# Attention rows moved and divided by transfers instead of transposes, and a reordered stretch between attention and experts

**Profile.** The page is one execution under the profiler, slowest core; times in us unless marked ns, Lnnn a source line. Parts: engine busy times, 40 slices in busy tenths (PEclk is TensorE's granted clock), DMA queues, the critical chain, the costliest instruction groups (busy, mean ns, idle before and its releaser), DMA issues.

```text
span 1729.8 us, 56146 instructions
## 1 busy us (share of the span) xinstructions
PE 1588.0 (92%) x24740; PEld 873.7 (51%) x24740; DVE 1245.4 (72%) x2768; ACT 1045.9 (60%) x1936; POOL 330.3 (19%) x625
## 2 busy tenths in 40 slices
PE   5699999999999999999999999999999951899997
PEld 3336445555545554555455455545555421567665
DVE  3288888888888888988889899898989318222211
ACT  3127777776777777777777687777877830222221
POOL 5002000220222013112201220031001010243432
PEclk8659999999999999999999999999999975799999
DMA  6940110020002002222210020012000021153531
GB/s 131 142 84 3 45 33 21 3 52 9 21 3 64 3 5 49 49 37 36 54 22 3 14 53 20 3 33 51 3 15 15 2 100 47 28 142 78 139 81 22
DMA packets 58924, 74.13 MB, mean 43 GB/s; under 512 B 8554, under 2 KB 51441, under 8 KB 58546
## 3 DMA queue, kind: packets, MB, share of 16 engines
q1 hardware_dynamic: 52536, 62.15, 15.5%
q0 software_dynamic: 6144, 8.39, 2.7%
HBM read 50.47 MB, written 19.66 MB: 41 GB/s over the span
## 4 chain that ended last, share of the span: by engine, by line
PE 76%; DVE 14%; issue 3%; ACT 2%; DMA 2%; POOL 1%; SPq 1%; DVEq 0%; POOLq 0%
PE ps L844 17%; PE ps L872 17%; PE ps L893 17%; DVE max_of_chunks L1414 11%; PE ps L1108 7%; PE ps L1127 6%; PE ps L709 6%; ACT probs_or_context L1212 2%; DMA query_stack<-max_rows 1%; PE ps L729 1%; PE ps L750 1%; PE ps L911 1%; SPq L427 1%; PE ps L918 1%; DVE ln_stats L1338 1%
## 5 line engine op out<-in xcount | busy, mean ns | idle before, releaser
L1414 DVE TENSOR_REDUCE max_of_chunks<-ps 128x1 f32<-128x401 f32 x2048 | 1042.5, 568 | 172.4 <-PE ps L844 162.8
L1212 ACT ACTIVATE probs_or_context<-ps 128x512 f32<-128x512 f32 (+1 forms) x1664 | 923.5, 597 | 315.9 <-PE ps L872 306.5
L844 PE MATMUL ps<-key_stack,query_stack 96*32 96x401 bf16 x8192 | 746.3, 343 | 29.9 <-DVE max_of_chunks L1414 15.7
L872 PE MATMUL ps<-query_stack,key_stack 99*32 99x512 bf16 x6528 | 652.1, 382 | 10.5 <-DMA query_stack<-max_rows 5.5
L893 PE MATMUL ps<-probs_or_context,values_and_ones 128*32 128x256 f32 x6656 | 519.0, 380 | 3.3 <-ACT probs_or_context L1212 3.0
L844 PEld LDWEIGHTS ps<-key_stack,query_stack 96*32 96x32 bf16 x8192 | 244.3, 97 | 257.7 <-DVE max_of_chunks L1414 108.7
L872 PEld LDWEIGHTS ps<-query_stack,key_stack 99*32 99x32 bf16 x6528 | 193.5, 97 | 189.7 <-ACT probs_or_context L1212 34.8
L893 PEld LDWEIGHTS ps<-probs_or_context,values_and_ones 128*32 128x32 f32 x6656 | 202.8, 110 | 129.9 <-ACT probs_or_context L1212 51.5
L619 POOL TENSOR_TENSOR max_parts<-zero_column,max_work 128x16 bf16<-128x16 f32 x32 | 7.0, 218 | 845.7 <-DVE max_work L1420 845.7
L1108 PE MATMUL ps<-query_stack,key_stack 128*128 128x512 f32 x256 | 115.7, 607 | 0.7 <-ACT query_stack L1298 0.7
L1303 ACT ACTIVATE key_stack<-ps,bias_columns 128x512 f32<-128x512 f32 x64 | 44.0, 687 | 118.9 <-PE ps L1108 118.9
(11 more groups left out here) (167 smaller groups left out, 799.0 us busy)
## 6 DMA issues: line engine op xcount, KB each, us to landing
key_stack<-in_L_ffn_W_dram SPq DMA_DIRECT2D x16, 1024.0 KB, 8.3
query_stack<-q_parts_scratch SPq DMA_DIRECT2D x48, 256.0 KB, 4.3
key_stack<-k_parts_scratch SPq DMA_DIRECT2D x48, 200.1 KB, 5.0
q_parts_scratch<-parts SPq DMA_DIRECT2D x24, 256.0 KB, 2.9
k_parts_scratch<-key_stack SPq DMA_DIRECT2D x2, 1200.8 KB, 10.9
k_parts_scratch<-parts SPq DMA_DIRECT2D x9, 256.0 KB, 3.1
out_dram<-x_resident SPq DMA_DIRECT2D x4, 512.0 KB, 3.1
normed_tokens_scratch<-x_normed SPq DMA_DIRECT2D x4, 512.0 KB, 4.4
```

Of the source, the lines that this page charges most:

```text
L844: ins = pe.matmul(ps[c0:c0 + COLS, bank, 0:MC], Qs[0:MAXROW, q0 + c0:q0 + c0 + COLS], ks[0:MAXROW, h, m0:m0 + MC], start=True, stop=True, ...
L872: ins = pe.matmul(ps[c0:c1, SCB + bank, :], ks[0:ROWS, h, kt * P + c0:kt * P + c1], Qs[0:ROWS, q0:q0 + 512], start=True, stop=True, tile_p ...
L1212: act.activation(probs[0:r, par, j, :], ps[0:r, SCB + bank_of(4 * kt + j)[0], :], ACT.Exp, scale=SCALE).then_inc(s_exp, 1)
L1414: dve.tensor_reduce(mpart[:, u % 2, n // 4, n % 4:n % 4 + 1], ps[:, bank_of(n)[0], 0:MC], AX.X, ALU.max).then_inc(s_mx, 1)
```

**Starting point.**

| what | value |
| --- | --- |
| time, median of 3 | 1729.76 us (1727.5 to 1731.28) |
| time of the profiled execution | 1731.54 us, span 1729.8 us |
| TensorE busy | 1588.0 us (92%) |
| VectorE busy | 1245.4 us (72%) |
| ScalarE busy | 1045.9 us (60%) |
| GpSimd busy | 330.3 us (19%) |
| chain that ended last, by engine | PE 76%, DVE 14%, issue 3%, ACT 2%, DMA 2%, POOL 1% |
| VectorE's row maxima in that chain (L1414) | 11% |

**Computes.**

```python
x = x + attn0(layernorm(x), ctx)       # 16 heads of 16, softmax over 1601 context rows
x = x + moe0(layernorm(x))             # top-1 of 8 experts, capacity 100, one shared matrix
x = x + attn1(layernorm(x), ctx)       # as attn0, other weights
x = x + moe1(layernorm(x))             # each of 8 experts picks its best 512 tokens, W1, gelu, W2

def attn(query, ctx):
    q, k, v = query @ Wq + bq, ctx @ Wk + bk, ctx @ Wv + bv        # split into 16 heads
    out = softmax(q @ k.T * 16 ** -0.5) @ v
    return out @ Wo + bo
```

**Change tried.** Inside the loop the turns and turns back are gone. SyncE moves the four sum rows of a unit into a tile of 128 partitions and 16 columns, VectorE inverts that tile, SyncE stores it to DRAM and reads it back spread over the rows, and moves the attention rows straight to where the projection reads them. GpSimd multiplies the two, for two units at once. Only the last unit is still turned by TensorE. The loads of the next queries (`stack_q`) and of the second layer's keys (`stack_k`) are cut into parts and issued between these transfers. Behind the loop the projections and turns have a PSUM bank each, the last layer norm is VectorE's instead of GpSimd's, and the values of the slot lists are made expert by expert.

```diff
+    d_scr = nc.dram_tensor("inverse_sums_scratch", [4, 512], F32, kind="Internal").ap()
...
-        otok = sb("attn_tokens", [P, 4, C])
+        oden = sb("inverse_sums_spread", [P, 512])
+        dcol = sb("sums_in_columns", [P, 16])
+        otok = rest[:, :, :].rearrange("p c (t q) -> p (c t) q", t=2)
         oT = sb("attn_normed_T", [P, NC, 512])
-        rden = sb("denominators", [P, 4, 4])
...
-            def stack_q(vb, apart=True):
+            def stack_q(vb, r0, r1, apart=True):
 
                 b = vb % QB
                 q0 = (vb & 1) * (H * 512)
-                for r, part in enumerate(QPART):
+                for r in range(r0, r1):
+                    part = QPART[r]
...
+            def move_attn(u):
+
+                vb, g = u // G, u % G
+                sp.wait_ge(s_osb, u + 1)
+                for j in range(4):
+                    sp.dma_start(dcol[32 * j:32 * (j + 1), :],
+                                 osb[32 * j + HD:32 * j + HD + 1, :].rearrange("a (n q) -> a n q", q=16)).then_inc(s_dcol, 16)
+                if g == 0 and vb > 0:
+                    sp.wait_ge(s_pj, 2 * vb)
+                p0 = g % 2 * 64
+                for j in range(4):
+                    sp.dma_start(oT[p0 + HD * j:p0 + HD * (j + 1), g // 2, :], osb[32 * j:32 * j + HD, :]).then_inc(s_omove, 16)
+
+            def store_sums(u):
+                sp.wait_ge(s_dinv, u + 1)
+                if u > 0:
+                    sp.wait_ge(s_omove, 80 * u + 64)
+                sp.dma_start(d_scr.rearrange("j (n q) -> (j n) q", q=16), dcol[:, :]).then_inc(s_dst, 16)
+
+            def spread_sums(u):
+
+                g = u % G
+                sp.wait_ge(s_dst, 16 * (u + 1))
+                if g % 2 == 0 and u > 0:
+                    sp.wait_ge(s_on, u // 2)
+                p0 = g % 2 * 64
+                sp.dma_start(oden[p0:p0 + 64, :], d_scr.unsqueeze(1).broadcast_to([4, HD, 512])).then_inc(s_omove, 16)
...
+                loads = g == 2 and vb + 1 < NB
+                keys = u - 1 - FIRST_SWAP if FIRST_SWAP < u - 1 < FIRST_SWAP + G else None
+                if u > 0:
+                    move_attn(u - 1)
+                if keys is not None:
+                    stack_k(1, keys, 2, 4)
+                if loads:
+                    stack_q(vb + 1, 2, 3)
+                if u > 0:
+                    store_sums(u - 1)
+                if loads:
+                    stack_q(vb + 1, 3, 4)
+                if u > 0:
+                    spread_sums(u - 1)
+                if loads:
+                    stack_q(vb + 1, 4, 6)
+                if keys is not None:
+                    stack_k(1, keys, 4, 6)
...
+                if g == 1 and vb + 1 < NB:
+                    stack_q(vb + 1, 0, 2)
...
+            def divide(u):
+
+                pool.wait_ge(s_omove, 80 * (u + 1))
+                c = u % G // 2
+                pool.tensor_tensor(oT[:, c, :], oT[:, c, :], oden[:, :], ALU.mult).then_inc(s_on, 1)
...
+                if g % 2 == 0 and u > 0:
+                    divide(u - 1)
+                if u == NU - 1:
+
+                    pool.wait_ge(s_omove, 80 * u)
+                    pool.tensor_tensor(oT[0:64, 1, :], oT[0:64, 1, :], oden[0:64, :], ALU.mult).then_inc(s_on, 1)
...
-            norm("f", NB - 1)
...
-            def turn_attn():
-                take_misc()
-                pe.wait_ge(s_osb, osbT_seen.next())
-                for t in range(4):
-                    ins = pe.transpose(ps[:, MISC, t * P:(t + 1) * P], osb[:, t * P:(t + 1) * P], ident[:, :])
-                ins.then_inc(s_oTmm, 1)
-                leave_misc(s_on, norm_seen)
-
-            def turn_back(c):
-                take_misc()
-                for t in range(4):
-                    ins = pe.transpose(ps[:, MISC, t * P:(t + 1) * P], otok[:, t, c * P:(c + 1) * P], ident[:, :])
-                ins.then_inc(s_o2, 1)
-                leave_misc(s_oT, oTc_seen)
-
-            def project_out(vb, i):
-                take_misc()
+            def project_out(vb, i, bank=MISC):
+                if bank == MISC:
+                    take_misc()
+                pe.wait_ge(s_on, 2 * vb)
                 if vb == QB + 1 and i == 0:
                     pe.wait_ge(s_wo2, 16)
                 for t in range(2 * i, 2 * i + 2):
                     for kc in range(NC):
-                        ins = product(ps[:, MISC, (t % 2) * C:(t % 2 + 1) * C], oT[:, kc, t * P:(t + 1) * P],
+                        ins = product(ps[:, bank, (t % 2) * C:(t % 2 + 1) * C], oT[:, kc, t * P:(t + 1) * P],
                                       wo[:, kc, :], start=(kc == 0), stop=(kc == NC - 1))
...
-                    if kt == 1 and u > 0:
-                        turn_attn()
                     if g == 0 and vb > 0:
-                        if kt in (4, 5):
-                            turn_back(kt - 4)
...
-            turn_attn()
-            turn_back(0)
-            turn_back(1)
-            project_out(NB, 0)
-            project_out(NB, 1)
-            turn_tokens("f", NB - 1, 0)
-            pe.wait_ge(s_xa, 2 * NB)
-            turn_tokens("f", NB - 1, 1, bank=PVB)
+            take_misc()
+            pe.wait_ge(s_osb, NU)
+            for t in range(4):
+                ins = pe.transpose(ps[:, MISC, t * P:(t + 1) * P], osb[:, t * P:(t + 1) * P], ident[:, :])
+            ins.then_inc(s_oTmm, 1)
+            pe.wait_ge(s_otok, 1)
+            for t in range(4):
+                ins = pe.transpose(ps[:, SCB, t * P:(t + 1) * P], otok[:, t, P:2 * P], ident[:, :])
+            ins.then_inc(s_o2, 1)
+            pe.wait_ge(s_oT, 1)
+            pe.wait_ge(s_mx, 64 * NU)
+            project_out(NB, 0, bank=0)
+            project_out(NB, 1, bank=1)
+            pe.wait_ge(s_osb, NU)
+            turn_tokens("f", NB - 1, 0, bank=2, first=True)
+            turn_tokens("f", NB - 1, 1, bank=PVB, first=True)
...
-            pe.wait_ge(s_rsel, 1)
-
             def slot_sums(e, half, bank):
-
+                pe.wait_ge(s_rsel, e + 1)
...
-                    if g == 0 and vb > 0 and kt in (5, 6):
-                        copy_attn_T(kt - 5)
...
-            copy_attn_T(0)
-            copy_attn_T(1)
+            act.wait_ge(s_o2, 1)
+            act.activation(oT[64:P, 1, :], ps[64:P, SCB, :], ACT.Copy).then_inc(s_oT, 1)
             act.wait_ge(s_sg, QB - 1)
             act.activation(sg[:, 0:512 * (QB - 1)], sg[:, 0:512 * (QB - 1)], ACT.Sigmoid).then_inc(s_sig, 1)
-            copy_tokens_T(1, 0)
+            copy_tokens_T(1, 0, bank=2)
...
+            def copy_attn(u):
                 dve.wait_ge(s_pv, pv_seen.next(KT))
+                if u > 0:
+                    dve.wait_ge(s_dcol, 64 * u)
+                    dve.wait_ge(s_omove, 80 * u)
                 dve.tensor_copy(osb[:, :], ps[:, PVB, :]).then_inc(s_osb, 1)
 
-            def divide(g):
-                dve.wait_ge(s_oTmm, oTmm.next())
-                turned = ps[:, MISC, :].rearrange("p (t j d) -> p t j d", t=4, j=4)
-                link(dve.reciprocal(rden[:, :, :], turned[:, :, :, HD]))
-                dve.tensor_tensor(otok[:, :, g * 4 * HD:(g + 1) * 4 * HD].rearrange("p t (j d) -> p t j d", j=4),
-                                  turned[:, :, :, 0:HD], rden[:, :, :].unsqueeze(3).broadcast_to([P, 4, 4, HD]),
-                                  ALU.mult).then_inc(s_on, 1)
+            def invert(u):
+                dve.wait_ge(s_dcol, 64 * (u + 1))
+                dve.reciprocal(dcol[:, :], dcol[:, :]).then_inc(s_dinv, 1)
...
-                                copy_attn()
+                                copy_attn(u - 1)
                         if place == 4:
                             if kt == 2 and u > 0:
-                                divide((g - 1) % G)
+                                invert(u - 1)
...
-            copy_attn()
-            divide(G - 1)
-            add_attn(NB - 1, 0)
-            add_attn(NB - 1, 1)
-            dve.wait_ge(s_xa, 2 * NB)
-            stats("f", NB - 1, 0, 4)
-            variance("f", NB - 1)
-
-
+            copy_attn(NU - 1)
+            dve.wait_ge(s_oTmm, 1)
+            turned = ps[:, MISC, :].rearrange("p (t j d) -> p t j d", t=4, j=4)
+            sums = dcol[:, :].rearrange("p (t j) -> p t j", t=4)
+            dve.wait_ge(s_dst, 16 * (NU - 1))
+            link(dve.reciprocal(sums, turned[:, :, :, HD]))
+            dve.tensor_tensor(otok[:, :, 192:256].rearrange("p t (j d) -> p t j d", j=4), turned[:, :, :, 0:HD],
+                              sums.unsqueeze(3).broadcast_to([P, 4, 4, HD]), ALU.mult).then_inc(s_otok, 1)
             prefix_, digit_, cand_ = thr[:, 0:1], thr[:, 1:2], thr[:, 2:3]
             link(dve.memset(prefix_, 0))
             link(dve.tensor_copy(cand_, jtab[:, 0:1]))
+            for i in range(2):
+                add_attn(NB - 1, i, bank=i)
+                dve.wait_ge(s_xa, 2 * NB - 1 + i)
+                stats("f", NB - 1, 2 * i, 2 * i + 2)
+            variance("f", NB - 1)
+
+
```

(122 more changed lines are left out.)

**Outcome.** Run time went down by 2.4%.

The changed kernel takes 1688.06 us (median of 4; 1685.61 to 1689.96) against 1730.52 us before, a ratio of 0.9759 with a 95% interval of 0.9745 to 0.9773: 42 us less.

What follows compares the result with a forecast made beforehand. The prediction took TensorE to set the loop's pace, with VectorE close behind. It summed 25 + 3 - 3 + 8 + 5 = 38 us saved, hence 1692 us, range 1678 to 1714.

Steps and rivals of the forecast that it cites:

- TensorE's turns: Attention loop: removing the transposes of attention rows frees 30 us of TensorE on the path, counted as 25 us saved.
- VectorE's division and the waits on it: Attention loop: VectorE loses its division, about 0.4 us a unit, and TensorE short waits for it; 3 us saved.
- new waits: Attention loop: sums and rows now travel by transfers, expected to fit at a cost of 3 us.
- between loop and token choice: Behind the loop: second projection unblocked, half the statistics moved under it, norm on VectorE; 8 us saved in all.
- slot values: Ahead of the first gather: one expert's values need about 2 us, which saves 5 us.
- the forecast's plan: Attention loop: storing, spreading and GpSimd's multiply follow by about step 6 of a unit, when the projection comes.
- Its 4 us from the copy to the landed sums: Attention loop: copy, four issues and a landing make some 4 us; VectorE wants the sums 6.2 us later.
- a wait of 1.8 us: Behind the loop: the second projection no longer waits for the first to be added, 1.8 us.
- half of 1.4 us of statistics: Behind the loop: half the statistics move under the second projection, part of the 8 us.
- 8.57 - 4 us for the norm: Behind the loop: GpSimd's small operations and normalizations ran 1412.79 to 1421.36 us; on VectorE estimated at 4 us.
- The way to slower that was named: Attention loop: sums land behind larger loads, VectorE's inverse delays maxima 2 us a unit; 62 us lost, 1754 us; slower 0.09.

**Why the prediction was right.**

The forecast was 1692 us, as 38 us saved: 25 us of TensorE's turns, 3 us for VectorE's division and the waits on it, 3 us of new waits against them, 8 us between loop and token choice, 5 us at the slot values. Measured were 1688.06 us, 42 us saved.

**The main cause: TensorE's turns, on the path in the loop.** The forecast counted 30 us of them and expected 25 us back, since VectorE sets the pace for part of the time. With turns whose result nobody reads put back into the changed kernel at their old places, TensorE's busy time in the loop rose by 28.6 us, the loop by 24.5 us and the kernel's time by 22.8 us to 1710.9 us. This is more than half of the 42 us, and the share assumed (25 of 30) was nearly the measured one (24.5 of 28.6). The reason given, that VectorE sets the pace for part of the time, is shown in part: of the 4 us that the turns found idle, about half were waits for VectorE's maxima (2.2 us fewer), and 1.3 us the wait for GpSimd.

**VectorE's division and the waits on it** were put at 3 us. The work itself was worth little: with 31 multiplications put back, 7.9 us of VectorE's busy time, the kernel took 1689.58 us, 1.5 us more. TensorE's waits for the division in the loop before (4.4 us in seven places, where its next turn needed the shared bank) are gone with it.

**New waits in the loop** were put at 3 us. Between 140 and 1340 us VectorE waits 3.4 us in all for the sums, in 5 units, and TensorE once for GpSimd, 4.0 us, at the projection of the first layer's last block. There SyncE had issued two loads of the second layer's keys, 200 KB each, just ahead of the sums' store. From the changed kernel's timeline (start, us), and last its windows over the projection (us, busy and instructions of each engine, clock, DMA share, GB/s):

```profile
768.15 1.05 SPq L399 DMA_DIRECT2D key_stack<-k_parts_scratch  x2
769.56 0.34 SPq L499 DMA_DIRECT2D inverse_sums_scratch<-sums_in_columns  x1
774.06 0.58 SPq L508 DMA_DIRECT2D inverse_sums_spread<-inverse_sums_scratch  x1
...
780.63 1.26 POOL L670 TENSOR_TENSOR attn_normed_T<-attn_normed_T,inverse_sums_spread 128x512 f32<-128x512 f32 x1 [21.28 <-DMA inverse_sums_spread<-inverse_sums_scratch]
...
783.10:786.55 3.45, 3.45 (x42) 2.27 (x36) 0.88 (x2) 1.19 (x2) 0.00 (x0) 0.51 0.00 0
```

The store of 8 KB, at the median 2.2 us from issue to landing, held up the spread for 4.5 us; that the loads ahead of it are the reason is read from their order and was not tried. Behind TensorE's wait of 4.0 us its clock was at the lower level for 3.4 us (a mean of 0.51 in the last line), which is another 1.7 us or so by estimate. So the forecast's plan, GpSimd's multiply done by about step 6 of the unit, had too little room in this one unit. Its 4 us from the copy to the landed sums were low as well: with the inverse moved one step earlier, so that it had to wait for them, it began 4.3 to 7.1 us behind the copy's start, against two steps of some 6 us. The forecast's division and new waits cancel to nothing; what is left of the loop's 27.2 us beside the turns is 2.7 us. That it is VectorE's relief and the waits on the division less the new waits fits the numbers, but was not run by itself.

**Between loop and token choice** 8 us were forecast, which its own pieces (a wait of 1.8 us, half of 1.4 us of statistics, 8.57 - 4 us for the norm) make only about 7, and 11.4 us were measured. The norm on VectorE went as estimated: 3.97 us (1378.81 to 1382.78) instead of 8.57, so 4.6 us. The wait that the forecast read, 1.76 us, was the weight loader's; the matmuls themselves were idle for 0.9 us. From the second projection's end to the norm 0.6 us were saved by statistics that ran under it. These three make 6.1 us, below the forecast, and three pieces that no step of it had make up for them. The two projections took 4.5 us of TensorE instead of 7.3 us, since its clock was back at the full level before they ended: 2.8 us. The last block is turned back once instead of twice, which brought 1.4 us from the copy to the first projection (5.42 us before, 3.99 us after; 5.38 us where the stretch behind the loop was changed alone and both turns back stayed). And the two turns of the normalized tokens now follow each other without a pause (1.9 us instead of 2.9), most of the 1.1 us by which the way from the norm's end to the first count fell (8.21 to 7.15). The total of this term came near by luck: its wait was sized too large and its sum rounded up, and what it left out was larger still.

**Slot values**: 5 us forecast, 6.1 us measured, because one expert's values take 1.3 us, not 2. Here nothing came between: the gather, and with it the eight experts, started earlier by nearly the whole 45.9 us by which the span is shorter. With the stretch behind the loop changed alone, on the kernel before, the time fell by 16.2 us to 1713.41 us.

**The way to slower that was named is real, and one step away.** The forecast priced sums that hold up VectorE's inverse, and with it the maxima, for 2 us in each unit at 62 us (1754 us). With the inverse moved one step earlier, and nothing else, VectorE waited 2.0 us a unit and the kernel took 1750.45 us, slower than before the change. That the two numbers nearly agree is luck. The forecast's 62 us were a pause of 2 us in each unit and nothing else; the trace has 45 us of TensorE's pauses and 21 us of longer busy time, some 17 us of it because the clock was at the lower level behind ten of 30 pauses. The trigger that the forecast named, larger loads ahead of the sums, was not tried either. What made the change pay is that the inverse stands two steps (some 6 us) behind the copy.

**What to carry to other kernels.**

Where one engine is busy 97% of a stretch, taking work off it pays nearly its busy time (here 24.5 of 28.6 us), and work on the engine beside it hardly counts as long as each piece is short (7.9 us of VectorE's busy time for 1.5 us). What replaces that work must be timed, not only moved: put what waits for a transfer far enough behind its issue, because in this loop a wait of 2 us a unit in VectorE's program order was not made up again, although VectorE is idle 13% of the time. Read an idle time from the engine that does the work, not from its weight loader, and compare traces by the same marks in both rather than by shares.

**What the runs showed of the hardware.**

A pause of about 2 us in the middle of a loop with TensorE nearly always busy can cost more than itself. With the inverse a step early, TensorE paused for 2.05 us and the granted clock was 0.60 on average over the next 4.3 us, that is mostly the lower of its two levels (1.2 and 2.4 GHz), while it was busy all of that time; then it was 1.00 again. This followed ten of the 30 pauses in that loop (0.7 to 3.5 us long), 37.5 us at the lower level in all; it followed one of 1.87 us and not one of 2.49 us, so the length of the pause alone does not decide. In the changed kernel's loop it happened once, for 3.4 us behind the 4.0 us in which TensorE waited for GpSimd. The lower level showed outside the loop as well: the 64 matmuls of the last two projections kept TensorE busy for 7.28 us in the kernel before (mean clock 0.51 around them), 6.17 us with only the stretch behind the loop changed (0.58), and 4.50 us in the changed kernel (0.80). Windows of the changed kernel, from those projections' start to their end:

```profile
1371.80:1373.00 1.20, 1.20 (x12) 0.59 (x16) 0.00 (x0) 1.20 (x1) 0.00 (x0) 0.50 1.10 358
1373.00:1374.70 1.70, 1.70 (x32) 0.91 (x28) 0.00 (x0) 1.53 (x2) 0.00 (x0) 0.82 0.25 73
1374.70:1376.40 1.70, 1.63 (x32) 0.67 (x24) 1.44 (x3) 0.00 (x0) 0.00 (x0) 1.00 0.00 0
```

In the kernel before there was a gap of 0.88 us between the two projections (the add that freed the shared bank), and both ran at or near the lower level (0.50 to 0.53). The gap alone is not the cause: with only the stretch behind the loop changed there is none, and the mean was still 0.58. Which of the earlier gaps made the difference between 0.51, 0.58 and 0.80 was not tried. The Trainium skill, TensorE: Matmul & The Clock Gate, "Loop structure matters more than you think", says that the loop nest decides whether matmuls stay at the full clock, and that a long wait for a transfer between them loses it. The runs agree in part: the loop had 3.4 us at the lower level without a pause in each unit and 37.5 us with one, though the waits here were for VectorE, and twenty of the thirty kept the full clock.
